# Attention recurrence in stretches of two head pairs, with fixed PSUM banks, in an eight-core macaron kernel

**Profiler page.** How to read it: one execution, slowest core, us unless ns; L and a number is a source line. 1 busy time by engine, 2 the same in 40 slices (tenths; PEclk the granted TensorE clock), 3 DMA queues, 4 the chain that set the end, 5 groups by cost and what they waited for, 6 DMA issues and landing times.

```text
span 2600.9 us, 57949 instructions; the slowest of 8 cores (2596.6 to 2600.9 us)
## 1 busy us (share of the span) xinstructions
PE 2579.8 (99%) x19712; PEld 1193.8 (46%) x19712; DVE 2124.4 (82%) x3535; ACT 1332.2 (51%) x2636; POOL 221.2 (9%) x373
## 2 busy tenths in 40 slices
PE   7999999999999999999999999999999999999999
PEld 3444444444444444444444444444444444444444
DVE  6888888888788888787888878787888888888885
ACT  4444444444465666555666556666553444444441
POOL 1000000000001111111111111111120000000000
PEclk9999999999999999999999999999999999999999
DMA  9747786664423334434333343433474545545442
GB/s 156 185 98 208 165 186 146 171 159 117 137 63 84 75 77 85 96 79 96 79 79 81 84 95 81 97 76 81 107 209 123 137 121 123 145 99 146 112 132 98
DMA packets 215951, 304.73 MB, mean 117 GB/s; under 512 B 77920, under 2 KB 126064, under 8 KB 214640
## 3 DMA queue, kind: packets, MB, share of 16 engines
q0 software_dynamic: 77216, 133.23, 26.6%
q1 hardware_dynamic: 138448, 167.80, 21.8%
HBM read 241.22 MB, written 109.05 MB: 135 GB/s over the span
## 4 chain that ended last, share of the span: by engine, by line
PE 97%; DVE 1%; DMA 1%; issue 1%; ACT 0%; POOL 0%; DVEq 0%; SPq 0%; ACTq 0%; POOLq 0%
PE P L500 97%; DMA s_W_wkf<-wkf 1%; DMA s_xres<-x 0%; DVE s_xk L1292 0%; DVE s_lam L1475 0%; DVE s_tr L1312 0%; ACT s_kr L1008 0%; DVE s_st L1523 0%; DVE s_xsq L1255 0%; ACT L992 0%; ACT s_em L1094 0%; DVE s_xres L1323 0%; DVE s_xres L1331 0%; DVE s_d L1284 0%; POOL s_W_wkf L422 0%
## 5 line engine op out<-in xcount | busy, mean ns | idle before, releaser
L500 PE MATMUL P<-s_xk,s_W_wkf 128*128 128x512 bf16 x2048 | 455.7, 380 | 5.6 <-DMA s_W_wkf<-wkf 3.3
L500 PE MATMUL P<-s_xr,s_W_wr 128*128 128x512 bf16 x2048 | 447.9, 379 | 0.0
L500 PE MATMUL P<-s_kact,s_W_wvf 128*128 128x512 bf16 x2048 | 447.4, 379 | 0.4 <-DVE s_tr L1312 0.4
L500 PEld LDWEIGHTS P<-s_xk,s_W_wkf 128*128 128x128 bf16 x2048 | 200.5, 98 | 244.5 <-issue 11.5
L500 PEld LDWEIGHTS P<-s_kact,s_W_wvf 128*128 128x128 bf16 x2048 | 200.1, 98 | 242.1 <-issue 0.8
L500 PEld LDWEIGHTS P<-s_xr,s_W_wr 128*128 128x128 bf16 x2048 | 200.3, 98 | 241.1 <-issue 0.2
L1312 DVE SCALAR_TENSOR_TENSOR s_tr<-P,s_s 128x512 bf16<-128x512 f32 x256 | 167.7, 684 | 137.6 <-PE P L500 135.8
L1008 ACT ACTIVATE s_kr<-P 128x512 bf16<-128x512 f32 x256 | 148.7, 595 | 230.1 <-PE P L500 149.4
L1015 ACT ACTIVATE s_s<-P 128x512 bf16<-128x512 f32 x256 | 148.7, 597 | 199.3 <-PE P L500 199.0
L500 PE MATMUL P<-s_xn,s_W_wg 128*128 128x512 bf16 x1024 | 242.6, 380 | 0.3
L500 PE MATMUL P<-s_xn,s_W_wk 128*128 128x512 bf16 x1024 | 241.9, 379 | 0.0
(11 more groups left out here) (134 smaller groups left out, 3321.0 us busy)
## 6 DMA issues: line engine op xcount, KB each, us to landing
s_xres<-x SPq DMA_DIRECT2D x62, 1024.0 KB, 8.3
s_xb<-x POOLq DMA_DIRECT2D x94, 512.0 KB, 7.8
x<-s_xres SPq DMA_DIRECT2D x32, 1024.0 KB, 5.5
s_xa<-x POOLq DMA_DIRECT2D x128, 256.0 KB, 3.7
x<-s_xa POOLq DMA_DIRECT2D x128, 256.0 KB, 2.6
o<-s_xres SPq DMA_DIRECT2D x30, 1024.0 KB, 5.0
s_xres<-x SPq DMA_DIRECT2D x4, 512.0 KB, 7.9
s_W_wkf<-wkf POOLq DMA_DIRECT2D x4, 512.0 KB, 12.1
```

Of the source, the lines that this page charges most:

```text
L500: return e.matmul(*args, skip_group_check=True, **kw)
```

**Starting point.**

| | before |
|---|---|
| time, median of 3 (lowest, highest) | 2661.1 us (2602.82, 2703.7) |
| profiled execution's own time | 2603.49 us |
| its span | 2600.9 us, the slowest of 8 cores (2596.6 to 2600.9) |
| TensorE busy | 2579.8 us (99%) |
| VectorE busy | 2124.4 us (82%) |
| ScalarE busy | 1332.2 us (51%) |
| chain that ended last | PE 97% |
| scale_q, PSUM 128x512 (L1483), mean | 688 ns |
| y sum, bf16 128x1024 (L1565), mean | 681 ns |
| exp and ln of G, 128x512 (L1108, L1110), mean | 597 and 724 ns |

**Reference program.**

```python
def ffn(x, W_r, W_k, W_v, mu_r, mu_k):
    x_prev = jnp.concatenate([jnp.zeros((B, 1, C), x.dtype), x[:, :-1, :]], axis=1)
    xr = mu_r * x + (1.0 - mu_r) * x_prev
    xk = mu_k * x + (1.0 - mu_k) * x_prev
    r = jax.nn.sigmoid(jnp.einsum('btc,dc->btd', xr, W_r))
    k_act = jnp.square(jax.nn.relu(jnp.einsum('btc,dc->btd', xk, W_k)))
    return r * jnp.einsum('btc,dc->btd', k_act, W_v)

def attn(x, Wq, Wk, Wv, Wg, Wo, gamma, beta):
    q, k, v = (split_heads(jnp.einsum('btd,ed->bte', x, W)) for W in (Wq, Wk, Wv))
    a = jax.nn.sigmoid(split_heads(jnp.einsum('btd,ed->bte', x, Wg)))
    def step(h, inp):
        q_t, k_t, v_t, a_t = inp
        h = a_t[..., None] * h + k_t[..., None] * v_t[..., None, :]
        return (h, jnp.einsum('bhd,bhde->bhe', q_t, h))
    _, y = jax.lax.scan(step, h0, (q, k, v, a))
    return jnp.einsum('btd,ed->bte', layernorm(y, gamma, beta), Wo)

x = x + 0.5 * ffn(layernorm(x), ...)
x = x + attn(layernorm(x), ...)
x = x + 0.5 * ffn(layernorm(x), ...)
```

**Change tried.** The unit of the attention loop becomes two pairs of heads (NM = 64 iterations M). An iteration of TensorE is G, G, extra, extra, Q, [the two norm matmuls], K, Q, K, extra, extra, and one block of 128 small matmuls: intra and from_state of M-2, scores of M, products of M-1. The rotation of banks and its count of evacuations go; every tile has its bank: G and the last extras in PT, the first extras and the norm matmuls in PX (the scores' banks), Q and K in PH and PY (the states' and Y's). The recurrence's VectorE and ScalarE operations cover two pairs in one instruction. The extras, the sums of y and x and the DMA buffers are placed anew, there is one hp instead of four, and the last group's y norm is taken from sums, as in the others.

```diff
-def norm_at(N):
-    a, j = N // NJ, N % NJ
-    if j == 3 and a >= 1:
+def norm_at(M):
+    a, s = M // 4, M % 4
+    if s == 2 and a >= 1:
         return ("y", a - 1)
-    return ("x", A0 + a + 1) if j == 1 else None
+    return ("x", A0 + a + 1) if s == 0 else None
...
+def extras(M):
+    a, s = M // 4, M % 4
...
+    if s == 0:
+        return o(a - 2, 4, 5) + v(0, 1)
+    if s == 1:
+        return v(2, 3) + o(a - 2, 6, 7)
+    return v(4, 5, 6, 7) if s == 2 else o(a - 1, 0, 1, 2, 3)
...
-    PB = [P[0], P[1], P[2], P[7]]
-    PX = P[3:5]
-    PY = P[5:7]
+    PT, PX, PH, PY = P[0:2], P[2:4], P[4:6], P[6:8]
...
+            def stat_bank(M, h):
+                t = extras(M)[h]
+                if t:
+                    evacuated(t)
+                else:
+                    masked(M, h)
...
-            for N in range(NN):
-                ln = norm_at(N)
+            for M in range(NM):
+                ln = norm_at(M)
+                g_tile(M, 0)
+                g_tile(M, 1)
+                extra(M, 0)
+                extra(M, 1)
+                q_tile(M, 0)
                 if ln:
-                    mean_of_sums(*ln, N)
-                proj("Q", N, "wq", t_q)
-                proj("K", N, "wk", t_kk)
-                if N >= 1:
-                    block_of(N)
-                if ln:
-                    mean_of_squares(*ln, N)
-                if N + 1 < NN:
-                    proj("G", N + 1, "wg", t_g)
-                for kind, z in extras(N):
...
+                    mean_of_sums(*ln, M)
+                    mean_of_squares(*ln, M)
+                k_tile(M, 0)
+                q_tile(M, 1)
+                k_tile(M, 1)
+                extra(M, 2)
+                extra(M, 3)
+                block_of(M)
...
 # VectorE
+            for M in range(NM):
...
+                if M >= 1:
+                    o_extra(M - 1, 2)
+                    o_extra(M - 1, 3)
+                    mask_s(M - 1)
+                if M >= 2:
+                    state_first(M - 2)
+                    state_between(M - 2)
+                scan(2 * M)
+                if M >= 2:
+                    state_second(M - 2)
+                    update_h(M - 2)
+                if M >= 3:
+                    y_sums(M - 3)
+                o_extra(M, 0)
+                scan(2 * M + 1)
+                o_extra(M, 1)
+                if s == 1:
+                    for p in (2, 3):
+                        (u_norm if last else x_norm)(A0 + a + 1, p)
+                scale_q(2 * M)
...
+                scale_k(2 * M)
+                if ln:
+                    var_of_sums((ly if ln[0] == "y" else lx)(ln[1]), PX[1])
...
+                scale_q(2 * M + 1)
...
+                scale_k(2 * M + 1)
...
 # ScalarE
+            for M in range(NM):
...
+                if M >= 3:
+                    y_evac_squares(M - 3)
+                g_evac(2 * M)
+                if M >= 3:
+                    y_evac_crossed(M - 3)
+                decays(2 * M)
+                g_evac(2 * M + 1)
+                v_evacs(M, 0, 1)
...
```

More of the change, by code:

```diff
@@ L29 @@
 NN = NG * NJ
+NM = NN // 2
 def is_attn(i):
@@ L75, in ffn_units, with v, o @@
     return out
[L78 to L93, removed]
-    for N in range(NN):
-        ln = norm_at(N)
[L96 to L100, removed]
+def extras(M):
+    a, s = M // 4, M % 4
+    def v(*n):
+        return [("V", NJ * a + m) for m in n]
+    def o(g, *n):
+        return [("O", NJ * g + m) if g >= 0 else None for m in n]
+    if s == 0:
[3 more added lines that the diff above has]
+    return v(4, 5, 6, 7) if s == 2 else o(a - 1, 0, 1, 2, 3)
 FU = ffn_units()
-AU = attn_units()
 FU1 = FU[A0 - 1, "V", NJ - 1] + 1
[L106 to L112, removed]
 def kind(L):
@@ L118, in kind @@
         return "rows"
-    return "matmul" if L in (lx(F2 + 1), ly(NG - 1)) else "sums"
+    return "matmul" if L == lx(F2 + 1) else "sums"
 def row_ops(L):
@@ L188, in build_program @@
     o = FW + 16 * KB
[L189 to L198, removed]
+    hp = at("hp", 2 * TW, BF16, o)
+    q = [at(f"q{s}", TW, BF16, o + KB * (2 + s)) for s in range(6)]
+    k_ = [at(f"k{s}", TW, BF16, o + KB * (8 + s)) for s in range(2)]
+    kT = [at(f"kT{s}", TW, BF16, o + KB * (10 + s)) for s in range(4)]
+    st = [at(f"st{s}", 2 * TW, BF16, o + KB * (14 + 2 * s)) for s in range(2)]
+    ep = at("ep", TW, BF16, o + 18 * KB)
+    em = at("em", TW, BF16, o + 19 * KB)
+    la = at("la", TW, F32, o + 20 * KB)
+    lam = at("lam", TW, F32, o + 22 * KB)
+    xa = ([at(f"xa{s}", TW, F32, o + (24 + 2 * s) * KB) for s in range(4)]
           + [at(f"xa{4 + s}", TW, F32, o + 2 * s * KB) for s in range(4)])
@@ L288, in build_program @@
     evF = [sem(f"ffn_bank_evacuated_{b}") for b in range(6)]
-    evA = [sem(f"attn_bank_evacuated_{b}") for b in range(4)]
+    a_g, a_vt = sem("g_evacuated"), sem("v_evacuated")
+    v_q, v_k, v_o = sem("q_scaled"), sem("k_scaled"), sem("o_added")
     t_stat, t_fb1, t_fb2 = sem("stat_rows"), sem("mean_bcast"), sem("rstd_bcast")
@@ L385, in sync @@
             for N in range(NN):
[L386 to L391, removed]
+                if N == NN - 2:
                     e.wait_ge(t_vt, NN)
@@ L479, in gpsimd @@
             for a in range(NG):
+                for kind, z in [t for t in extras(4 * a)[0:2] if t]:
+                    turn(z)
                 xbload(A0 + a + 2)
[L481 to L487, removed]
+                for kind, z in [t for t in extras(4 * a + 1)[2:4] + extras(4 * a + 3) if t]:
+                    turn(z)
+            for z in range(NN - NJ - 4, NN - NJ):
+                turn(z)
+            xaload(NN - 5)
             for z in range(NN - 4, NN):
@@ L741, in proj, with g_tile, q_tile, k_tile @@
                 n.then_inc(signal, 1)
-            def v_tile(z):
+            def g_tile(M, h):
+                N = 2 * M + h
+                if N % NJ == 0:
+                    e.wait_ge(v_app, 4 * (A0 + M // 4) + 4)
+                if M == 0:
+                    e.wait_ge(evF[h], FU1 // 6)
+                elif extras(M - 1)[2 + h]:
+                    evacuated(extras(M - 1)[2 + h])
+                else:
+                    e.wait_ge(a_g, N - 1)
+                proj(PT[h], N, "wg", t_g)
+            def q_tile(M, h):
+                if h == 0:
+                    if M == 0:
+                        e.wait_ge(evF[4], FU1 // 6)
+                    elif M >= 2:
+                        e.wait_ge(v_hmid, M - 1)
+                elif M == 0:
+                    e.wait_ge(v_var, lx(A0) + 1)
+                elif M >= 3:
+                    e.wait_ge(a_y, M - 2)
+                proj((PH if h == 0 else PY)[0], 2 * M + h, "wq", t_q)
+            def k_tile(M, h):
+                if h == 0:
+                    if M == 0:
+                        e.wait_ge(evF[5], FU1 // 6)
+                    elif M >= 2 and (M - 2) // 4 < NG - 1:
+                        e.wait_ge(v_h, M - 1)
+                elif M == 0:
+                    e.wait_ge(a_rs, rows_done(lx(A0)))
+                elif M >= 3:
+                    e.wait_ge(a_y, M - 2)
+                proj((PH if h == 0 else PY)[1], 2 * M + h, "wk", t_kk)
+            def v_tile(p, z):
                 a, n, b = z // NJ, (z % NJ) // 4, z % 4
@@ L762, in o_tile, with extra @@
                 n.then_inc(t_o, 1)
+            def extra(M, n):
+                t = extras(M)[n]
+                if not t:
+                    return
+                if n < 2:
+                    masked(M, n)
+                else:
+                    e.wait_ge(a_g, 2 * M + n - 1)
+                (v_tile if t[0] == "V" else o_tile)((PX[0], PX[1], PT[0], PT[1])[n], t[1])
             def y_half(c, hh):
                 return hh if c == 0 else 1 - hh
[L768 to L771, removed]
-                        for hh in range(2):
[L773 to L784, removed]
-                        for c in range(2):
[L786 to L791, removed]
@@ L793, in products @@
-            def products(N, first):
-                a, j = N // NJ, N % NJ
-                for b in range(4):
-                    for c in range(2 if a < NG - 1 else 1):
-                        for hh in range(2):
-                            v0 = D * b + 128 * j + 64 * hh
-                            k0 = 128 * b + 64 * hh
-                            i = mm(PX[c][64 * hh:64 * hh + 64, 256 + 64 * b:256 + 64 * b + 64],
-                                   kT[N % 3][64 * c:64 * c + 64, k0:k0 + 64], V[64 * c:64 * c + 64, v0:v0 + 64],
-                                   start=(first and b == 0), stop=(b == 3), tile_position=(64 * c, 64 * hh))
-                i.then_inc(t_h, 1)
@@ L851, in block_of, with intra @@
-            def block_of(N):
-                block_waits(N)
-                if N >= 3:
-                    intra(N - 3)
-                if N - 1 < NN:
-                    scores(N - 1)
-                if N >= 2 and N - 2 < NN:
-                    products(N - 2, N - 1 >= NN)
```

(170 more changed lines are left out.)

540 lines of the change are left out of this document (194 added, 346 removed).

**Outcome.** The edit cost 2.2% of the run time.

The changed kernel takes 2660.5 to 2661.5 us where the kernel before takes 2601.7 to 2602.8: the ratio is 1.0225, with a 95% interval of 1.021 to 1.0239. It is slower, by 59 us.

The account below looks back on a forecast made before the run. The prediction took TensorE to bound the attention stage. Its terms gave 2603.5 - 19.5 - 3 + 14 + 3 = 2598 us, set at 2596 because the counted wait may be shorter, range 2576 to 2622 us.

Parts of the forecast that it names:

- The larger blocks save 19.5 us: Recurrence on TensorE in attention: 131 blocks become 66 with twice the products, 65 x 0.30 = 19.5 us less.
- The way out: TensorE, from the end of a recurrence block's four products to the next projection: 0.21 us of a block's 0.83 us.
- The smaller saving of 3 us: The last group's square statistics on TensorE become two matmuls, put at some 3 us less.
- 65 ways in and out: TensorE's entry to and exit from recurrence blocks, 0.09 and 0.21 us: 65 fewer, at 0.30 us each 19.5 us less.
- The mean-of-squares matmul waits 1.0 us in 14 groups, 14 us: First iteration of each group: this matmul shares a bank with the second O tile; VectorE needs 9.9 us against 8.9.
- The third iteration of a group and the joint to the last FFN stage cost 3 us: Third iteration (four V tiles, y statistics), on the edge by count, and attention's joint to the last FFN stage: 3 us more.
- The strongest way to the other side: VectorE and ScalarE lag, each of 64 iterations waits 1 us at a fixed bank: 2645 us; slower by over 2%: 0.05.

**Why the prediction was wrong.**

The prediction was no change (2596 us for 2603.5), and the kernel became 59 us slower. The main cause: TensorE was busy 99% of the time before, with 0.7 us of waits in the attention stage; the larger block gained 15 us there, and the new order brought 63.8 us of waits and about 10 us of lowered clock. The largest part, 24.6 us of waits and 7.3 us of lowered clock, is TensorE waiting for its own instructions in and behind the blocks of 128 short matmuls.

- "The larger blocks save 19.5 us": right in kind, 15 us in size. Two pairs take 18.65 us in the undisturbed timeline for 18.88. The way out had been read from one place of the timeline as 0.21 us; there 0.19 us pass from the start of the last short matmul to the next projection, and 0.12 in the median of all blocks. The smaller saving of 3 us, by the last group's statistics, came about as put: 34 matmuls fewer, about 2.6 us by their starts.
- The prediction took off 65 ways in and out and let the small matmuls run on at 0.13 us for sixteen, however many stand in a row. This step failed, and it is the largest item. A block of 128 short matmuls passes in 1.2 us, and in 20 places TensorE then stood still for up to 2.9 us on the slowest core: 24.6 us, and 7.3 us more at a lowered clock behind four of these gaps. What it waited for is its next instructions. On the six cores with complete records all 109 gaps over 0.25 us end 1.2 to 1.6 us after a packet of 16384 bytes on the queue of instructions has landed, and 2.2 to 3.0 us after it started, always at the same place of a block of 256 instructions; in the kernel before, each of 678 such packets had landed at least 2.56 us before TensorE came to its first instruction. The Trainium skill (Runtime: NRT & Kernel Launch, "Instruction fetch mechanics") has refills of 256 instructions, which is 122 matmuls, their weight loads and some waits; the trace agrees with the size. With half of the short matmuls left out one such gap was left on six cores; with a quarter of them moved three tiles ahead 5 to 8 a core, 6 to 11 us for 20 to 25; with the block cut in half by a single tile, as many as before and 10 to 19 us. So it is the number of short matmuls among some 120 in a row that counts, not the length of one stretch. What sets the moment at which a packet starts stays open.
- "The mean-of-squares matmul waits 1.0 us in 14 groups, 14 us": right, 1.1 us in nearly every one of 14 groups, 15.8 us. Its reason was half right. The sum of VectorE's operations gave the time, but ScalarE's chain (exponentials, exp and ln of the second G tile, the second scan) ends nearly as late: with the y sums moved from ahead of the O adds to behind them the wait only fell to 12.8 us. With the two matmuls one tile (1.73 us) later it was zero, and the kernel took 2631 us, 20.7 us less than with the reloads of the next stage held back alone (2651.9 us).
- "The third iteration of a group and the joint to the last FFN stage cost 3 us": the third iteration cost next to nothing, the joint 18 us, 15.3 of them one wait. The step missed that O adds stand ahead of the last state updates on VectorE and need a tile of x through four buffers, while 6 MB of reloads (two weights and x) start just then. With the reloads held back until the last O add the wait was 6.3 us and the time 2651.9 us.
- The prediction put nothing on the start of attention: four of its first six blocks waited 6.5 us for the scaling of K, and two K tiles 1.6 us for the state, since a block now needs the K of its own iteration, where it needed that of the iteration before, and the first iterations have few extra tiles in between (the reason is read from the two programs; no run changed it).
- "The strongest way to the other side" (every iteration waits 1 us at a fixed bank, 2645 us) named the wrong place. No bank waited in all iterations; four different causes of 8 to 32 us each did it. Its time was nearer than the prediction's, and that is luck.

With the two norm matmuls one tile later and the reloads held back the kernel took 2631 us (ratio 1.011), so the larger block was still slower than the small ones by 28 us. That the rest would go with the gaps was not tried: it takes an order that keeps two-pair blocks and spreads their matmuls, and each further way in and out costs 0.23 us an iteration, which is all that the larger block had gained.

**What to carry to other kernels.**

Where TensorE is busy 99% of the time, count what a change takes off its sequence (here 0.23 us an iteration) against every wait that it could bring in, the start and the end of the stage too; there is no slack to pay from. Keep bursts of very short matmuls apart: 64 of them with 40 large ones behind ran without a gap, 128 did not, and shifting a quarter of them away by three tiles did more than cutting them in two with one tile. When TensorE stands still and waits for nothing that the profile shows, set the gaps beside the packets of the queue of instructions. Before an O add or any consumer is placed ahead of a critical update, look at what else starts on the DMA queues at that moment.

**What the runs showed of the hardware.**

- TensorE stands still in runs of 64x64 matmuls, at fixed places of the program, 0.25 to 2.9 us each and 19 of them on core 7 in the changed kernel, up to 4.0 us on core 5. Each ends 1.2 to 1.6 us after one of the 165 packets of 16384 bytes on the queue of instructions has landed.
- Some of the pieces put down to issue are missing records and no idle time. Two cores of every execution have fewer matmuls than weight loads in the trace (19422 for 19678 on cores 0 and 6 of the changed kernel), and just these show many small pieces of issue time, most of them at the first matmul behind a block, where the tile counts a matmul too few: 29.4 us in 78 pieces on core 0, 24.6 us in 20 on core 7 of the same execution. The kernel before has 23.0 us in 128 pieces on its core 0, and that core's span, 2600.6 us, is no longer than core 7's. Of a tile of eight matmuls seven are there (a timeline of TensorE, kernel before, core 0):

```profile
1206.66 1.67 PE L500 MATMUL P<-s_xn,s_W_wg 128*128 128x512 bf16 x7 [0.16 <-issue]
```

- In the changed kernel the granted clock fell behind the four gaps of 1.86 to 2.87 us (0.58 from 801 to 806 us, behind a gap of 2.38 us), so most of that time at the lower level of 1.2 GHz; sixteen large matmuls then took up to 6.1 us for 3.6. Behind the other gaps, of 1.53 us or less, they kept their pace. The length of the gap does not settle it: after a wait of 2.34 us that ended at 761.38 us the clock stayed at 1.00. The Trainium skill (TensorE: Matmul & The Clock Gate, "What's actually happening") describes a gate that follows how busy the array was; the trace agrees in that the clock fell only where TensorE had stood still, with 1.00 in the busy stretches.
